# Dense softmax of a graph attention layer: the score addition on POOL, the maximum on DVE, the xl copies on ACT

**Profiler page.** One profiled execution on the slowest core, in us unless ns is written; L12 is line 12 of the kernel. 1 busy time (PEld: TensorE's weight loads), 2 busy tenths in 40 slices (PEclk: granted clock), 3 DMA queues, 4 the chain that ended last, 5 costly groups with the idle time before them and its releaser, 6 DMA issues. The chain is left out here.

```text
span 3136.6 us, 36357 instructions
## 1 busy us (share of the span) xinstructions
PE 2105.1 (67%) x10571; PEld 1730.9 (55%) x10576; DVE 1410.4 (45%) x1794; ACT 646.5 (21%) x1087; POOL 953.1 (30%) x935
## 2 busy tenths in 40 slices
PE   5865000078888884006775989978998879794967
PEld 4243000067777774005664778866887768673856
DVE  6522000089999980009866241133423552343247
ACT  0021000045555540003323130022200211214021
POOL 1677677628777776740000000000000000000000
PEclk9988555589999995557888999988999989896989
DMA  1264500122222222035316351143421653443154
GB/s 43 83 220 139 2 2 2 49 66 57 58 55 55 58 77 97 2 124 216 141 49 222 118 195 60 54 165 141 168 80 54 231 205 109 158 164 128 54 204 166
DMA packets 131045, 334.72 MB, mean 107 GB/s; under 512 B 44538, under 2 KB 52269, under 8 KB 129553
## 3 DMA queue, kind: packets, MB, share of 16 engines
q1 hardware_dynamic: 105081, 329.13, 30.7%
q0 software_dynamic: 24448, 1.95, 1.9%
q10 hardware_dynamic: 1440, 2.62, 0.2%
HBM read 231.96 MB, written 101.30 MB: 106 GB/s over the span
## 5 line engine op out<-in xcount | busy, mean ns | idle before, releaser
L702 POOL DMA_INDIRECT s_tab<-sc_score_st,sc_pair_st x444 | 519.0, 1169 | 163.1 <-issue 125.6
L284 POOL DMA_INDIRECT edge_tab<-pr_rec_st,pr_slot_st x320 | 381.0, 1191 | 119.5 <-issue 85.0
L804 PE MATMUL sc_msgs<-sc_xlr_hi,sc_hot_t 128*128 x888 | 231.4, 298 | 64.0 <-issue 40.5
L1103 PE MATMUL so_turn<-so_ident,so_prob 128*128 128x128 f32 x400 | 65.7, 337 | 254.8 <-ACT so_prob L1070 202.8
L804 PE MATMUL sc_msgs<-sc_xlr_lo,sc_hot_t 128*128 x888 | 220.2, 283 | 0.0
L804 PEld LDWEIGHTS sc_msgs<-sc_xlr_hi,sc_hot_t 128*128 128x128 f32 x888 | 169.0, 190 | 82.5 <-issue 82.5
L779 PE MATMUL sc_msgs<-sc_ident,sc_local 128*111 128x128 f32 x8 | 2.0, 434 | 315.8 <-DVEq L873 315.8
L1103 PEld LDWEIGHTS so_turn<-so_ident,so_prob 128*128 128x128 f32 x400 | 61.4, 179 | 259.6 <-issue 257.6
L1407 PE MATMUL x_acc<-x_right_hi,x_left_hi 128*128 128x512 f32 x480 | 190.2, 396 | 12.4 <-DVE x_right_lo L1492 9.3
L1407 PE MATMUL g_acc<-g_right_hi,g_left_hi 128*128 128x512 f32 x400 | 163.5, 409 | 50.5 <-ACT g_right_hi L1342 27.0
L1407 PE MATMUL x_acc<-x_right_lo,x_left_hi 128*128 128x512 f32 x480 | 188.0, 392 | 0.0
(11 more groups left out here) (303 smaller groups left out, 4586.2 us busy)
## 6 DMA issues: line engine op xcount, KB each, us to landing
sc_rows<-row_tab SPq DMA_DIRECT2D x111, 256.0 KB, 3.3
s_tab<-pr_empty SPq DMA_DIRECT2D x10, 2560.0 KB, 10.4
so_scores<-s_tab SPq DMA_DIRECT2D x10, 2560.0 KB, 9.8
m_left_in<-adj_tab SPq DMA_DIRECT2D x20, 640.0 KB
g_left_in<-adj_tab SPq DMA_DIRECT2D x20, 640.0 KB
mean<-m_y SPq DMA_DIRECT2D x20, 512.0 KB, 2.9
x_row_in<-x SPq DMA_DIRECT2D x20, 512.0 KB, 4.2
x<-x_y SPq DMA_DIRECT2D x20, 512.0 KB, 2.9
```

The costliest lines, as they stand in the source:

```text
L284: eng.indirect_dma_start(edge_tab, bass.IndirectOffsetOnAxis(ap=slot_st[:, k, s:s + 1], axis=0), rec_st[:, k, s * 4:s * 4 + 4], None).then ...
L702: eng.indirect_dma_start(s_tab, bass.IndirectOffsetOnAxis(ap=pair_st[:, k, c:c + 1], axis=0), score_st[:, k, c * HEADS:(c + 1) * HEADS], N ...
L804: mm = eng.matmul(msgs[:, at:at + HID], hot_t[:, k, 2 * c + t, :], part[:, bass.ds(tile, 1), t * HID:(t + 1) * HID].rearrange("p a n -> p ...
L1103: mm = eng.transpose(turn[:, d, s * P:(s + 1) * P], prob[:, d, h, s * P:(s + 1) * P], ident[:, :])
```

**Starting point.**

| What | Value |
| --- | --- |
| Median time | 3145.11 us |
| Profiled execution: its time, its span | 3138.3 us, 3136.6 us |
| Softmax stage, first instruction of POOL to the first of the next stage | 1386.12 to 1624.46 us |
| 1424 to 1500 us, busy | PE 53.98, DVE 65.30, ACT 27.73, POOL 1.45 us; granted clock 0.83 |
| 1500 to 1592 us, busy | PE 67.83, DVE 78.60, ACT 26.53, POOL 3.62 us; granted clock 0.81 |
| Combined pass (L1134), whole stage | 40 of 2520 ns, 99.3 us |
| Multiply by the counts (L1154), whole stage | 40 of 1474 ns, 57.3 us |

**Task.**

```python
xl = (x @ Wl).reshape(n, H, D); xr = (x @ Wr).reshape(n, H, D)
msg = xl[src] + xr[dst]
e = jnp.einsum('ehd,hd->eh', jnp.where(msg > 0, msg, 0.2 * msg), att)
m = jax.ops.segment_max(e, dst, num_segments=n)
p = jnp.exp(e - m[dst])
denom = jax.ops.segment_sum(p, dst, num_segments=n)
out = jax.ops.segment_sum((p / (denom[dst] + 1e-16))[..., None] * xl[src], dst, num_segments=n)
return out.reshape(n, HID) @ W_up
```

**Patch.** POOL now adds the node terms to the scores (strided view, the heads of a pair lie beside each other) and writes `prob`; DVE takes the plain maximum of `prob`; POOL's product with the inverted denominators (`divide`) stands between its additions, in program order; the two copies of xl go from POOL to ACT, ahead of the exponentials; and a buffer of scores is free for the next load after POOL's addition.

```diff
@@ sync
                 if t >= 4:
-                    eng.wait_ge(topped, half((q - 2) * HEADS + HEADS - 1, d) + 1)
+                    eng.wait_ge(added, half((q - 2) * HEADS + HEADS - 1, d) + 1)
@@ gpsimd
-            eng.wait_ge(xl_in, 16)
-            heads = landed.rearrange("p t (r two d) -> p t r two d", r=2, two=2)
-            for a in range(2):
-                eng.tensor_copy(left[:, :, :, 2 * a * HD:(2 * a + 1) * HD], heads[:, :, :, a, :]).then_inc(left_ready, 1)
-            for m in range(UNITS // 2):
+            def adds(n):
+                q, h = n // HEADS, n % HEADS
+                for d in range(2):
+                    t = 2 * q + d
+                    eng.wait_ge(lin_in, 16)
+                    eng.wait_ge(scores_in[t % 4], 16 * (t // 4 + 1))
+                    if n >= HEADS:
+                        eng.wait_ge(turned, half(n - HEADS, d) + 1)
+                    eng.tensor_tensor(prob[:, d, h, :], scores[:, t % 4, :].rearrange("p (s h) -> p h s", h=HEADS)[:, h, :],
+                                      lin_b[:, h, :], ALU.add).then_inc(added, 1)
+
+            def divide(m):
                 q, r = m // 2, m % 2
                 eng.wait_ge(rest_turned, m + 1)
                 if r == 0 and q >= 2:
                     eng.wait_ge(left_out[q % 2], 32 * (q // 2))
                 eng.tensor_tensor(out_t[:, q % 2, r, :], value[:, m % 2, :], rest[:, m % 2, :], ALU.mult).then_inc(out_done, 1)
+
+            for n in range(UNITS):
+                adds(n)
+                if n >= HEADS + 2 and n % 2 == 0:
+                    divide((n - HEADS) // 2 - 1)
+            for m in range((UNITS - HEADS) // 2 - 1, UNITS // 2):
+                divide(m)
@@ scalar
+            eng.wait_ge(xl_in, 16)
+            heads = landed.rearrange("p t (r two d) -> p t r two d", r=2, two=2)
+            for a in range(2):
+                eng.activation(left[:, :, :, 2 * a * HD:(2 * a + 1) * HD], heads[:, :, :, a, :], ACT.Copy)\
+                   .then_inc(left_ready, 1)
             for n in range(HEADS):
                 exps(n)
@@ vector, tops(n)
                 for d in range(2):
                     t = 2 * q + d
-                    eng.wait_ge(lin_in, 16)
-                    eng.wait_ge(scores_in[t % 4], 16 * (t // 4 + 1))
-                    if n >= HEADS:
-                        eng.wait_ge(turned, half(n - HEADS, d) + 1)
-                    eng.tensor_tensor_reduce(prob[:, d, h, :], scores[:, t % 4, :].rearrange("p (s h) -> p h s", h=HEADS)[:, h, :],
-                                             lin_b[:, h, :], 1.0, -BIG, ALU.add, ALU.max, top[:, t, h:h + 1]).then_inc(topped, 1)
+                    eng.wait_ge(added, half(n, d) + 1)
+                    eng.tensor_reduce(top[:, t, h:h + 1], prob[:, d, h, :], AX.X, ALU.max).then_inc(topped, 1)
```

More of the change, by code:

```diff
@@ L996, in softmax_phase @@
         loops_added = sem("so_loops_added")
+        added = sem("so_added")
         topped = sem("so_topped")
```

**Forecast.** The prediction took POOL to become the bound: from 1409.7 us, 39 additions, seven gaps (53.2 us) and a last maximum put the last negation at 1606 against 1591.9, with an unchanged tail, so 14 us later: 3159 us, range 3132 to 3183.

**Effect.** The edit cost 0.66% of the run time.

The changed kernel takes 3161.58 us (median; 3152.65 to 3188.97) against 3145.11 us before, 16.5 us more. The ratio of the two is 1.0066, interval 1.0045 to 1.0087, that is 21 us slower, at least 14 and at most 27. Forecast were 3159 us and slower.

The account below looks back on a forecast made before the run.

Parts of the forecast that it names:

- DVE bound the old stage: Softmax stage before the change: DVE sets the pace, 20.7 us from one inversion to the next, idling 3.35 us for ACT.
- its pass would shrink to about 1.47 us: DVE's combined pass of 2.42 us becomes a plain pass, priced by the other DVE pass of this size, 1.47 us.
- The further step: DVE's two units in the softmax stage would come down from 20.7 us to about 17 us.
- An addition costs POOL 3.63 us: POOL's addition of 128x1280 for each half: 3.0 to 4.1 us, 3.6 likeliest, scaled by five from 0.725 us for 256 columns.
- A gap of 7.6 us: Every second unit POOL adds nothing for 7.6 us: maximum 1.47, negation to inversion 3.62, inversion 1.75, product 0.73.
- 22 us for two units: Four POOL additions plus the 7.6 us gap take 22 us against 20.7, so POOL becomes the bound.
- The last negation 14 us later: Softmax stage: the last negation comes at 1606 us against 1591.9 before, and the end comes 14 us later.
- the sum: From both score tiles at 1409.7: 39 additions, seven gaps (53.2 us) and a last maximum, giving the last negation at 1606 us.
- The tail is the same: Behind the last negation the work is the same, so the 14 us delay carries through to the end.
- the copies and the earlier reload are beside the path: ACT's copies and the earlier reload of scores lie beside POOL's path; no time was counted for them.
- The whole 14 us slower, 3159 us: Whole program: 3159 us, the end 14 us later; chance of slower 0.58, within 0.2% 0.15, faster 0.27.

**Why the prediction was right.**

The main cause: the work that left DVE (about 1 us a half) came back on POOL as an addition of 3.57 us a half, and POOL, which had been idle for most of the stage, then set its pace. Its program order also made it stand still in every second unit for an inversion that hangs on the addition it has just made. From the start of the stage to the last negation, 224.1 us, POOL spends 39 additions (139 us) and seven gaps (55 us) on this path; before, the same point came at 205.7 us.

The 18.4 us between the two are lost in two places. Up to the first inversion, where no product stands in POOL's way, the changed kernel loses 7.8 us (79.1 us against 71.2): there each half needs an addition of 3.57 us on POOL in place of a pass of 2.52 us on DVE, and POOL waits once, 4.6 us, for DVE. In the six rounds of two units behind it, each with one gap, it loses 8.8 us (134.1 us against 125.3). The last 1.8 us are lost behind them. Three changed variants, one trace each, bear this out:

- POOL read 1280 scores that lie beside each other in place of every fourth one, which mixes up the heads and leaves all other work. An addition took 2.91 us, the way to the first inversion fell to 72.1 us and the rounds to 126.2 us, the stage from 256.6 to 240.5 us (238.3 before), and the kernel was within the measurement of the old time (1.0010, interval 0.9983 to 1.0037).
- With the product one unit later, so that it hardly waited (0.4 us), the rounds fell to 125.9 us and the stage to 247.1 us. The way to the first inversion stayed at 79.7 us.
- With a maximum, which has one input, in place of DVE's small additions of the identity, which leaves the self loops out, the way to the first inversion fell to 75.1 us and the stage to 250.6 us.

The gains overlap: they add up to more than the 18.3 us that the stage had lost.

Point by point:

- *DVE bound the old stage, 20.7 us for two units, and its pass would shrink to about 1.47 us.* Right: the plain maximum takes 1.48 us, and DVE then waits for POOL. The 20.7 us are the shorter of two rounds that alternate; the mean is 20.9 us. The further step, that DVE's two units would come down to about 17 us without POOL in the way, did not show: with the product moved they took 21.0 us, and POOL then waited for transposes and scores.
- *An addition costs POOL 3.63 us, five times the product of 256 columns.* Right, 3.57 us. It was right by luck, by two errors that nearly cancel: contiguous columns cost less than that (2.91 us), and reading every fourth score adds 0.66 us, 23%. The Trainium skill, page "GPSIMD Engine Reference", section "Performance pitfalls for Q7 kernels", says that reads of GpSimd with a step above 8 bytes cost about half as much again; the direction agrees (the step here is 16 bytes, on one of two inputs), the size measured is 23%.
- *A gap of 7.6 us in front of the additions after each product, and 22 us for two units.* Right in kind, and 0.3 us short in the mean: POOL's idle time before the product was 6.9 to 7.5 us, plus 0.7 us for the product itself, and the five rounds between the inversions at 1485.61 and 1597.54 us took 22.4 us each.
- *The last negation 14 us later.* It came 18.4 us later; the sum was too small by 4 us. The step that failed is that nothing else would come in POOL's way: beside the additions and the gaps the sum has no term. The trace shows one wait of 4.6 us and three short ones, 2.0 us in all, and the seven gaps took 2 us more than the sum's 53.2; the additions, 0.06 us shorter than 3.63, gave 2.5 us back. Missing was what POOL does to DVE: additions of the identity to the counts, two inputs in SBUF, took 1.29 us each in place of 0.27 while POOL was adding, and the first four alone held up DVE's first multiply, the transposes and then POOL by 4.6 us. With a maximum (one input) in place of each, it took 0.26 us and the stage was 6.0 us shorter. The kernel before had shown it: two of its combined passes, with two inputs in SBUF, took 3.40 and 3.15 us beside POOL's copies of xl, and with the copies on ACT none took over 2.63 us. The Trainium skill, page "SBUF — State Buffer", section "SBUF: two separate sides", describes this: a DVE operation with two SBUF inputs and a reading GpSimd operation hold a port pair in turn, each for a whole instruction. The trace agrees: an addition of the identity that took 2.02 us ended at 1498.82 us, 0.2 us after POOL's running addition was over and its next began (1498.62).
- *The tail is the same, the copies and the earlier reload are beside the path.* Right for the tail (from the last negation to the end of the stage 32.6 us before, 32.5 after) and for the copies inside the stage: with them as the only edit it was 1.8 us longer, and with them on DVE the changed kernel measured 1.0068 of the old time, against 1.0066 with them on ACT. That they cost the whole program nothing is not shown (see below).
- *The whole 14 us slower, 3159 us.* 16.5 us by the medians, 21 us by the ratio. The stage explains 18.3 us of it in the trace; the stage behind it, of which the prediction said nothing, was 3 us longer there.

What stays open: the copies as the only edit measured 1.0031 (1.0014 to 1.0048), of which the stage explains 1.8 us; the trace has the rest mostly in the scatter ahead of the stage, 532.0 us against 519.0, code that no edit touches and that took 515.6 to 546.4 us over all traces. Whether moving code shifts that scatter was not tried. The stage that follows the softmax took 70.0 us in the one trace of the old kernel and 72.0 to 73.2 us in all others. Its later part had a granted clock of 0.84 in the old kernel and of 0.76 in the three others where it was read. The kernel with the copies alone shows it too (72.0 us), so it is not the work of the additions; its cause is not known. In the time of the whole program only the shorter addition stands clear of the changed kernel; what the gap costs is shown in the stage alone, by two traces with the product one unit later (247.1 and 248.0 us). The two edits together, shorter additions and the later product, were not run, nor was an order of the loads in which the scores do not stand behind the counts.

**What to carry to other kernels.**

Half of a pass moved to an idle engine is not half the time there: price it on that engine, with its own access pattern, before moving it (here 3.57 us for 1 us saved). Look at what already stands in the receiving engine's program order: work that was harmless there, because nothing followed it, becomes a gap in front of everything that follows. Look at the start of the pipeline apart from its rounds: here 7.8 of the 18.4 us were lost before the first gap, so removing the gaps could give back only about half. And ask what the gap hides: with it gone, POOL waited 31 us for transposes and 10 us for scores in place of the inversions. Last, look in the old trace for what the two engines do to each other when both are busy, before moving work between them.

**What the runs showed of the hardware.**

A POOL addition of 128 x 1280 fp32 took 2.91 us on contiguous inputs and 3.57 us with one input at a step of 16 bytes. While POOL ran such additions, DVE's additions of 128 x 128 with two SBUF inputs took 0.23 to 3.60 us (mean 1.29) in place of 0.27 us. A DVE pass of 128 x 1280 with two SBUF inputs took 3.15 and 3.40 us beside POOL's copies, and otherwise 2.42 to 2.63 us. Two plain DVE copies of 128 x 1280, with one input, took 2.55 and 4.15 us beside POOL's additions, and POOL's nine additions 1.1 us more; the copy was not run on DVE with POOL idle. A DVE maximum (one input) took 1.47 to 1.49 us each time, whether POOL was adding or not, and a multiply of PSUM by SBUF 1.47 us in both kernels.
